# A combine stage written without loops, its gathers reading the routing tables and its layer norm's root moved to ScalarE

## The edit

The three loops are written out, so that all addresses are constants. The gathers take their row numbers from `from_row` itself, and the sums their gates from `gates`, where before both were copied to small tiles for each group. The gathered rows have four buffers instead of two. GpSimd only gathers. The root is ScalarE's `Sqrt` followed by VectorE's `reciprocal`, and the normalisation is one `activation` of ScalarE for each tile with a scale and a bias, where the bias is minus the mean times the inverse root; VectorE subtracted and multiplied before.

```diff
@@ -785,20 +785,34 @@
 
 
         with ExitStack() as ph:
-            def pb(name, shape, dt=F32):
-                return [sb(f"c_{name}{u}", shape, dt, ph) for u in range(2)]
-            row_at, gt, got = pb("row_at", [P, GT, 2], U32), pb("gt", [P, GT, 2]), pb("got", [P, GT, 2, D])
+            def pb(name, shape, dt=F32, count=2):
+                return [sb(f"c_{name}{u}", shape, dt, ph) for u in range(count)]
+            GOT = 4
+            got = pb("got", [P, GT, 2, D], count=GOT)
             y = pb("y", [P, GT, D])
-            st, mv, ve, rs = pb("st", [P, GT, 6]), pb("mv", [P, GT, 2]), pb("ve", [P, GT]), pb("rs", [P, GT])
-            c_at, c_got, c_dve = sem("c_at"), [sem("c_got0"), sem("c_got1")], sem("c_dve")
-            c_x, c_stored = sem("c_x"), sem("c_stored")
+            st, mv, ve, rs, nb = pb("st", [P, GT, 6]), pb("mv", [P, GT, 2]), pb("ve", [P, GT]), pb("rs", [P, GT]), pb("nb", [P, GT])
+            eps = sb("c_eps", [P, 1], F32, ph)
+            c_got = [sem(f"c_got{u}") for u in range(GOT)]
+            c_taken, c_dve, c_var, c_dev, c_nb, c_x, c_stored = [sem("c_" + n) for n in "taken dve var dev nb x stored".split()]
             with nc.Block() as block:
                 @block.sync
                 def _(sp):
-                    with sp.Fori(0, SEQ) as b:
+                    for b in range(SEQ):
                         sp.wait_ge(c_x, 1).then_inc(c_x, -1)
-                        sp.dma_start(x_mid[:, bass.ds(b * GT, GT), :], X[:, bass.ds(b * GT, GT), :]).then_inc(c_stored, 16)
+                        sp.dma_start(x_mid[:, b * GT:(b + 1) * GT, :], X[:, b * GT:(b + 1) * GT, :]).then_inc(c_stored, 16)
                     sp.wait_ge(c_stored, 16 * SEQ)
+
+                @block.gpsimd
+                def _(g):
+                    for group in range(SEQ):
+                        u = group % GOT
+                        if group >= GOT:
+                            g.wait_ge(c_taken, 1).then_inc(c_taken, -1)
+                        for t in range(GT):
+                            for k in range(2):
+                                nc.gpsimd.indirect_dma_start(
+                                    got[u][:, t, k, :], None, slot_outs,
+                                    bass.IndirectOffsetOnAxis(ap=from_row[:, group * GT + t, k:k + 1], axis=0)).then_inc(c_got[u], 16)
 
                 @block.vector
                 def _(v):
@@ -806,54 +820,47 @@
                         ins.then_inc(c_dve, 1)
                         v.wait_ge(c_dve, 1).then_inc(c_dve, -1)
 
-                    def ask(group, u):
-                        nc.vector.tensor_copy(gt[u][:], gates[:, bass.ds(group * GT, GT), :])
-                        nc.vector.tensor_copy(row_at[u][:], from_row[:, bass.ds(group * GT, GT), :]).then_inc(c_at, 1)
-
-                    def combine(group, u, arrived, more):
-                        v.wait_ge(c_got[u], arrived)
+                    def add_rows(group):
+                        u, w = group % GOT, group % 2
+                        v.wait_ge(c_got[u], (group // GOT + 1) * 16 * 2 * GT)
+                        for k in range(2):
+                            for t in range(GT):
+                                tok = group * GT + t
+                                last = nc.vector.scalar_tensor_tensor(
+                                    out=y[w][:, t, :], in0=got[u][:, t, k, :], scalar=gates[:, tok, k:k + 1],
+                                    in1=X[:, tok, :] if k == 0 else y[w][:, t, :], op0=ALU.mult, op1=ALU.add)
+                            own(last)
+                        v.sem_inc(c_taken, 1)
                         for t in range(GT):
-                            last = nc.vector.scalar_tensor_tensor(
-                                out=y[u][:, t, :], in0=got[u][:, t, 0, :], scalar=gt[u][:, t, 0:1],
-                                in1=X[:, bass.ds(group * GT + t, 1), :].rearrange("p o d -> p (o d)"), op0=ALU.mult, op1=ALU.add)
+                            last = nc.vector.bn_stats(st[w][:, t, :], y[w][:, t, :])
                         own(last)
                         for t in range(GT):
-                            last = nc.vector.scalar_tensor_tensor(
-                                out=y[u][:, t, :], in0=got[u][:, t, 1, :], scalar=gt[u][:, t, 1:2],
-                                in1=y[u][:, t, :], op0=ALU.mult, op1=ALU.add)
-                        own(last)
-                        if more:
-                            ask(group + 2, u)
-                        own(layernorm(v, lambda t: y[u][:, t, :], st[u], mv[u], rs[u],
-                                      lambda t: X[:, bass.ds(group * GT + t, 1), :].rearrange("p o d -> p (o d)")))
-                        v.sem_inc(c_x, 1)
-
-                    for u in range(2):
-                        ask(u, u)
-                    with v.Fori(0, SEQ // 2 - 1) as pair:
-                        for u in range(2):
-                            combine(pair * 2 + u, u, pair * (16 * 2 * GT) + 16 * 2 * GT, True)
-                    for u in range(2):
-                        combine(SEQ - 2 + u, u, SEQ // 2 * 16 * 2 * GT, False)
-
-                @block.gpsimd
-                def _(g):
-                    def gather(u):
-                        g.wait_ge(c_at, 1).then_inc(c_at, -1)
+                            last = nc.vector.bn_aggr(mv[w][:, t, :], st[w][:, t, :])
+                        last.then_inc(c_var, 1)
+
+                    def shift(group):
+                        w = group % 2
+                        v.wait_ge(c_dev, 1).then_inc(c_dev, -1)
+                        own(nc.vector.reciprocal(rs[w][:], ve[w][:]))
+                        nc.vector.scalar_tensor_tensor(out=nb[w][:], in0=mv[w][:, :, 0], scalar=-1.0, in1=rs[w][:],
+                                                       op0=ALU.mult, op1=ALU.mult).then_inc(c_nb, 1)
+
+                    own(nc.vector.memset(eps[:], LN_EPS))
+                    for group in range(SEQ):
+                        add_rows(group)
+                        shift(group)
+
+                @block.scalar
+                def _(s):
+                    for group in range(SEQ):
+                        w = group % 2
+                        s.wait_ge(c_var, 1).then_inc(c_var, -1)
+                        nc.scalar.activation(ve[w][:], mv[w][:, :, 1], ACT.Sqrt, bias=eps[:, 0:1]).then_inc(c_dev, 1)
+                        s.wait_ge(c_nb, 1).then_inc(c_nb, -1)
                         for t in range(GT):
-                            for k in range(2):
-                                nc.gpsimd.indirect_dma_start(
-                                    got[u][:, t, k, :], None, slot_outs,
-                                    bass.IndirectOffsetOnAxis(ap=row_at[u][:, t, k:k + 1], axis=0)).then_inc(c_got[u], 16)
-
-                    gather(0)
-                    with g.Fori(0, SEQ // 2 - 1) as pair:
-                        for u in range(2):
-                            gather(1 - u)
-                            inverse_root(g, mv[u], ve[u], rs[u])
-                    gather(1)
-                    for u in range(2):
-                        inverse_root(g, mv[u], ve[u], rs[u])
+                            last = nc.scalar.activation(X[:, group * GT + t, :], y[w][:, t, :], ACT.Identity,
+                                                        scale=rs[w][:, t:t + 1], bias=nb[w][:, t:t + 1])
+                        last.then_inc(c_x, 1)
 
         route_stack.close()
         moe_stack.close()
```

## The computation

```python
def _layernorm(x, axis=-1, eps=1e-05):
    m = jnp.mean(x, axis=axis, keepdims=True)
    v = jnp.var(x, axis=axis, keepdims=True)
    return (x - m) / jnp.sqrt(v + eps)
...
out_ent = h2[exp_idx, pos_c] * (gate * keep.astype(dtype))[:, None]
moe_out = jnp.zeros((T, H_), dtype).at[tok].add(out_ent)
return hidden_after_attn + moe_out.reshape(S_, B_, H_)
...
x = _layernorm(x + _L0_ffn_ref(x, ...), axis=-1)
```

## The kernel as it stood

| what | value |
|---|---|
| time, median of 3 runs | 3365.02 us (3361.93 to 3365.36) |
| span of the profiled execution | 3366.4 us |
| last instruction of the experts stage ends (VectorE) | 1012.0 us |
| first instruction of the stage after the combine stage | 1210.72 us |
| busy from 1016 to 1191 us: GpSimd, VectorE, ScalarE, TensorE | 134.78, 62.08, 0, 0 us |

### One profiled run, no edit

One profiled execution on the slowest core, in us unless ns is written; L12 is line 12 of the kernel. 1 busy time (PEld: TensorE's weight loads), 2 busy tenths in 40 slices (PEclk: granted clock), 3 DMA queues, 4 the chain that ended last, 5 costly groups with the idle time before them and its releaser, 6 DMA issues. The chain is left out here.

```text
span 3366.4 us, 23947 instructions
## 1 busy us (share of the span) xinstructions
PE 1672.5 (50%) x5960; PEld 948.8 (28%) x5960; DVE 2449.8 (73%) x2543; ACT 1065.2 (32%) x1173; POOL 1928.4 (57%) x902
## 2 busy tenths in 40 slices
PE   7643443200990042314655655655656655655477
PEld 6543443100770010102222223223223222222233
DVE  4658888500113438998998998988998998998961
ACT  1111211000440023423543543533543543543422
POOL 1127556176007715786676676676676677677740
PEclk8866655555995565656877877877877877877789
DMA  1400000011442210000000000000000000000000
GB/s 49 185 0 1 0 0 0 4 49 37 155 140 62 71 40 13 0 0 0 0 10 7 4 10 7 4 10 7 3 10 6 3 10 7 4 4 7 4 7 7
DMA packets 41193, 78.60 MB, mean 23 GB/s; under 512 B 6273, under 2 KB 22841, under 8 KB 40960
## 3 DMA queue, kind: packets, MB, share of 16 engines
q1 hardware_dynamic: 32896, 61.59, 5.3%
q0 software_dynamic: 8192, 15.89, 1.7%
HBM read 40.61 MB, written 37.75 MB: 23 GB/s over the span
## 5 line engine op out<-in xcount | busy, mean ns | idle before, releaser
L1303 POOL TENSOR_TENSOR m_ch<-m_h,m_Cs 128x1024 f32<-128x1024 f32 x128 | 504.9, 3944 | 572.1 <-POOLq L1302 287.6
L1143 DVE TENSOR_TENSOR_SCAN m_h<-m_dA,m_dBx 128x1024 f32<-128x1024 f32 x256 | 727.5, 2882 | 25.2 <-DVEq L1140 25.2
L1331 PE MATMUL ps<-m_bc,m_sel 96*128 96x512 bf16 x512 | 189.0, 508 | 667.6 <-PEq L1444 610.4
L1306 POOL TENSOR_TENSOR m_ch<-m_h,m_Cs 128x1024 f32<-128x1024 f32 x128 | 385.1, 3009 | 0.0
L1003 ACT COPY m_Cs<-ps 128x1024 f32<-128x1024 f32 x128 | 129.3, 1010 | 609.6 <-ACTq L1002 609.6
L1124 DVE TENSOR_TENSOR m_dBx<-ps,m_dx 128x1024 f32<-128x1024 f32 x256 | 299.4, 1211 | 22.3 <-DVEq L1122 22.3
L1010 ACT ACTIVATE m_dA<-m_delta,m_rate 128x1024 f32<-128x1024 f32 x256 | 275.6, 1138 | 40.6 <-ACTq L1008 39.7
L1331 PEld LDWEIGHTS ps<-m_bc,m_sel 96*128 96x128 bf16 x512 | 50.6, 112 | 809.5 <-issue 794.9
L1314 POOL TENSOR_TENSOR m_acc<-m_acc,m_ch 128x1024 f32<-128x1024 f32 x88 | 252.1, 2865 | 38.8 <-POOLq L1281 27.1
L1420 PE MATMUL ps<-m_ha,wf 128*128 128x512 f32 x512 | 249.5, 642 | 4.7 <-PEq L1337 2.9
L1420 PE MATMUL ps<-m_hb,wf 128*128 128x512 f32 x512 | 247.5, 638 | 2.1 <-PEq L1337 2.1
(11 more groups left out here) (204 smaller groups left out, 3632.7 us busy)
## 6 DMA issues: line engine op xcount, KB each, us to landing
slot_rows<-zeros SPq DMA_DIRECT2D x20, 512.0 KB, 15.4
e_xe<-slot_rows SPq DMA_DIRECT2D x16, 640.0 KB, 3.9
slot_outs<-e_ye SPq DMA_DIRECT2D x32, 320.0 KB, 2.2
a_x<-x_dram SPq DMA_DIRECT2D x8, 512.0 KB, 3.9
e_we<-moe_dram SPq DMA_DIRECT2D x16, 256.0 KB, 2.8
x_mid<-X SPq DMA_DIRECT2D x8, 512.0 KB, 2.7
m_x_st<-x_mid SPq DMA_DIRECT2D x8, 512.0 KB, 3.6
m_xf<-x_mid SPq DMA_DIRECT2D x8, 512.0 KB, 3.6
```

The source lines that it names most:

```text
L1143: nc.vector.tensor_tensor_scan(h[:, k, :], dA[n % 2][:, k, :], dBx[n % 2][:, k, :], 0.0, ALU.mult, ALU.add).then_inc(s_h, 1)
L1303: nc.gpsimd.tensor_tensor(ch[:, 0, :], h[:, 0, :], Cs[n % 2][:], ALU.mult).then_inc(s_ch, 1)
L1306: own(nc.gpsimd.tensor_tensor(ch[:, 1, :], h[:, 1, :], Cs[n % 2][:], ALU.mult))
L1331: mm = nc.tensor.matmul(dst[:, c * BANK:(c + 1) * BANK], sel[0:96, r:r + 1].to_broadcast([96, P]), bc[q][:, c * BANK:(c + 1) * BANK], star ...
```

## Measured

New time over old: 0.9946, so faster.

The changed kernel takes 3346.21 us, the median of 4 runs (3341.26 to 3353.39), beside 3364.36 us for the kernel before (4 runs, 3361.93 to 3365.36). The ratio is 0.9946 with a 95% interval of 0.9931 to 0.9962, which is 12.8 to 23.2 us of 3364.36 saved. The profiled execution has a span of 3344.4 us.

What follows compares the result with a forecast made beforehand. GpSimd's queue of 128 gathers was taken to set the stage's pace; savings of 15 + 3 + 1 + 0.5 = 19.5 us, all on the path, gave 3365.0 - 19.5 = 3345.5 us, range 3339 to 3353.

Steps and rivals of the forecast that it cites:

- 15 us for six roots in the queue: Between groups of gathers: taking six inverse-root pairs, 2.5 us each, out of GpSimd's queue starts the last gather 15 us earlier.
- 3 us at the end: After the last gather: group 6 is normalised earlier, so group 7's sums begin when its rows land, 3 us more saved.
- 1 us for a cheaper root on the last group's path: From group 7's sums to the next stage: ScalarE root and two tiny VectorE operations replace GpSimd's pair, about 1 us less.
- Up to 1 us, counted as 0.5, for a first gather that waits for no copy: Stage start: the first gather no longer waits for VectorE's copies, saving up to 1 us, 0.5 in the sum.
- nothing later changes: After this stage: no further change, so the 19.5 us comes straight off the 3365.0 us total.
- The prediction's main way to the other side: Gathers reading the large routing table from straight code issue at 1.5, not 1.251 us: kernel 3377 us; slower overall given 0.03.
- straight code start more slowly: In the changed stage: a slower start of straight code, named as a possible smaller miss of 1 to 4 us.
- the loads of ScalarE's tables: In the changed stage: ScalarE loading its tables, named as a possible smaller miss of 1 to 4 us.

## Afterwards

### Why the prediction was right, and where its sizes were off

The main cause of the gain is that the layer norm's roots left the queue in which GpSimd issues the gathers. GpSimd set the pace of the stage: a gather kept it for 0.94 us and 0.3 us passed before the next, and six times between two groups of gathers it added a constant and took a power for the root, so that the step was 3.28 us instead of 1.25. GpSimd's part of the timeline of the kernel before shows the last of the six:

```profile
1166.77 0.95 POOL L845 DMA_INDIRECT c_got<-slot_outs,c_row_at  x1 [0.30 <-issue]
1167.75 0.26 POOL L116 TENSOR_SCALAR c_ve<-c_mv 128x8 f32<-128x8 f32 x1
1168.19 1.68 POOL L118 TENSOR_TENSOR c_rs<-c_ve,minus_half 128x8 f32<-128x8 f32 x1 [0.18 <-POOLq L117]
1170.06 1.09 POOL L845 DMA_INDIRECT c_got<-slot_outs,c_row_at  x1 [0.19 <-issue]
1172.28 0.96 POOL L845 DMA_INDIRECT c_got<-slot_outs,c_row_at  x1 [1.13 <-issue]
```

With the changed kernel's code, and those six pairs put back on tiles that nobody reads, the last gather came 172.3 us after the first; without them 159.8; in the kernel before 173.9. The converse also holds: with loops, copies and two buffers left as they were and only the arithmetic moved, the stage, from the last copy of experts' rows to the first instruction of the next stage, was 15.5 us shorter than before; with everything else changed, but the roots left on GpSimd and the normalisation on VectorE, it was 1.8 us shorter; with the whole change 17.7. Two buffers instead of four in the changed kernel made no gather wait for a buffer.

The prediction of 3345.5 us lies 0.7 us from the measured 3346.21. By its terms:

- 15 us for six roots in the queue. Measured: 14.1 us less between the first and the last gather. The mechanism was right; the size came from subtracting 127 steps at the median gather's duration (945 ns), 158.9 us, from the whole. Some gathers are slower than the median without any root beside them, so the changed kernel needed 159.8 us for the same 127 steps (mean gather 953 ns), and that is the missing 0.9. Nor were all of the 14.1 us the roots: the trace of before read step by step gives 6 x (3.28 - 1.25) = 12.2 us, 0.9 for the gather behind each power, which took 1.09 instead of 0.94 us, 0.8 for one pause of 1.13 instead of 0.30 us between the 113th and the 114th gather, which the changed kernel happened not to have, and 0.2 for other slow gathers.
- 3 us at the end, because the last group's sums no longer wait behind the root and the normalisation of the group before. Measured: from the last gather's start to those sums 5.6 us before, 2.8 after. This was right. In the kernel with the roots left on GpSimd it was 5.6 us still.
- 1 us for a cheaper root on the last group's path. This is the term that was most mis-sized: 1 us was taken off the way from the last group's sums to the next stage, as if the normalisation would take on ScalarE what it took on VectorE. The way from the sums to the normalisation did shrink by 1.1 us (9.5 to 8.4). But the normalisation itself grew from 2.14 to 3.18 us, and from its start to the next stage it was 6.3 instead of 5.6 us: 0.35 us net. With the normalisation alone put back on VectorE, the way from the last gather to the next stage fell from 17.6 to 16.4 us.
- Up to 1 us, counted as 0.5, for a first gather that waits for no copy. Measured: 0.4 us.

The sum of the stage was thus 17.7 us instead of 19.5, and the medians' difference was 18.15, with an interval from 12.8 to 23.2 us that holds both. Each term came out at its size or below it. That "nothing later changes" is true of the code, not of the times: from the opening of the next stage to the end of the span the same code took 2155.7 us in the profiled execution of before, 2151.2 in that of the changed kernel, and 2152.9 to 2156.2 in those of the six others. So the two profiled spans differ by 22.0 us, 4.5 of it behind the stage. The closeness of the total to the forecast is in part luck: the medians' difference fell 1.35 us short of the 19.5, but the sum had started from 3365.02 us, and the median of before with a fourth run is 3364.36, which took back 0.66. The agreement that counts is that of the stage.

The prediction's main way to the other side, that gathers which read a large table from straight code would issue more slowly, did not come true: the median gather took 944 ns with 0.30 us before the next. Nor did straight code start more slowly: the first gather started 4.4 us after the last copy of experts' rows, before 4.9. Nor did the loads of ScalarE's tables cost the stage anything: there was a single one for all eight alternations between the square root and the normalisation. Its 1.28 us stood between the first group's variances and its square root, so that VectorE sat idle for 1.85 us there instead of the 0.57 us of the last group, but the gathers beside it kept their step, and they set the pace. The Trainium skill, "ScalarE: Activation LUTs", section "Table sets: the hidden batching unit", says that cheap functions such as identity are in every set of tables. By that no switch of sets is needed here; the trace agrees, with one load. With the loops kept there were four, one for each turn of the loop over pairs of groups, where the same two functions alternate.

ScalarE's longer normalisation can be worked out. The Trainium skill, "ScalarE: Activation LUTs", section "What ACT_TABLE_LOAD costs", gives an activation of N columns with a bias from a tile as about 280 + 0.833 N ns, another 93 ns for a second operand of that kind (here the scale), and an overlap of 93 ns between neighbours. An estimate by that page of the Trainium skill for 128 columns is 480 ns for one and 0.48 + 7 x 0.387 = 3.19 us for eight; the trace agrees, with 479 ns and 3.18 us.

### What to carry to other kernels

When one engine's queue is the pace of a stage, look for every small operation of that queue that isn't the paced work itself: its own duration, the gap behind it, and the order that it forces on others, here 13 us for six pairs of operations on 8 columns, and 3 us because a group's root stood behind the last gather. Take the cost of such an insertion from the step over it, here 3.28 - 1.25 = 2.03 us and 0.15 for the slower gather behind it, and not from a total minus a median, which gave 2.5. And where the moved work ends the stage, give it to the engine that finishes it soonest: ScalarE was free, but VectorE, idle at that moment too, did the last normalisation a microsecond faster.

### What the runs showed that was not expected

A gather that GpSimd issues right behind a power takes 1.09 to 1.23 us instead of 0.94, with or without a use of the power's result; with unread roots and a wait behind each, the gather after that was slow as well in five of six places (1.11 us). Single gathers of 1.00 to 1.10 us occur in the changed kernel too, where no power stands in the queue, so slow gathers have another reason besides, which is open. And in four of the eight profiled kernels (the one before; the one with the loops kept; two buffers in the changed kernel; unread roots with waits) GpSimd paused once, by 0.8 to 1.9 us more than the usual 0.30 us, between the 113th and the 114th gather, the first two of the last group, whether the other groups came from a loop or from straight code. No idle time there is put down to a semaphore. What it waits for stays open.
